# First feed-forward of a four-layer attention kernel: from all experts over all tokens to tokens gathered by chosen expert

## The chip, the cores and the metric

The kernel runs on the 8 cores of one Trainium2 chip. There are four batch rows; each is computed by two cores, which do the same work up to the middle of the kernel and then keep half of the tokens each. No core talks to another. The metric is the device time in microseconds of the slowest core. A profile is one execution; its rows below come from core 6, which had the longest span.

## The reference, cut to what matters

The kernel is four layers, each an attention followed by a feed-forward, with a layer norm ahead of each. The change is in the feed-forward of layer 0. Each token chooses one of 8 router outputs; index 7 has no routed expert, so such a token gets only the shared expert, which every token gets.

```
def _L0_ffn_ref(x, router_w, up_w, gate_w, down_w, shared_up_w, shared_gate_w, shared_down_w):
    probs = jax.nn.softmax(jnp.einsum('bsd,de->bse', x, router_w), axis=-1)
    topk_vals, topk_idx = jax.lax.top_k(probs, 2)
    top1_val, top1_idx = topk_vals[..., 0], topk_idx[..., 0]
    hid = jnp.einsum('bsd,edh->ebsh', x, up_w) * jax.nn.silu(jnp.einsum('bsd,edh->ebsh', x, gate_w))
    mask = (top1_idx[None] == jnp.arange(7)[:, None, None]).astype(x.dtype)
    routed = jnp.einsum('ebsh,ehd,ebs->bsd', hid, down_w, mask)
    shid = jnp.einsum('bsd,dh->bsh', x, shared_up_w) * jax.nn.silu(jnp.einsum('bsd,dh->bsh', x, shared_gate_w))
    return 2.0 * top1_val[..., None] * routed + jnp.einsum('bsh,hd->bsd', shid, shared_down_w)
```

Per core: 256 tokens, width 128, hidden width 512, 7 routed experts and the shared one, all in float32.

## The kernel before, in words

Each engine has one instruction list, written out by hand, and the lists wait for each other on semaphores only. The order on every engine is layer 0 attention, context projections for layer 1, feed-forward 0 (`f0_pe`, `f0_act`, `f0_dve`), layer 1 attention, feed-forward 1, a distance table, a dynamic-programming sweep on VectorE alone, and the later layers.

Feed-forward 0 starts with a layer norm (`ln_dve`, `ln_pool`, `ln_pe`, `ln_act_copy`), which leaves the tokens normalised as rows in `xn` and transposed in `xnT`. TensorE multiplies `xnT` with the router weights (L670); VectorE takes the largest logit and its index (L746 to L740), ScalarE the exponentials (L714), and VectorE writes a coefficient per token and expert into `coef`, 1.0 for the shared expert.

Then all 8 experts run over all 256 tokens. For each expert there are two halves of the hidden width. For each half TensorE does two gate and two up matmuls of 256 columns into a pair of PSUM banks (L700), ScalarE applies Silu to the gate bank (L722), VectorE multiplies with the up bank into `hid` (L767). A half later TensorE does the down matmuls, 8 per expert with 128 columns (L686), and VectorE adds the product times the coefficient to the residual `xb` (L785, two instructions per expert). The banks are doubled, so TensorE may be two halves ahead. The last L785 signals `x_done`, for which the next layer norm waits, and the SyncE queue too, which then loads the weights of a later feed-forward. Between the halves VectorE fits in work for other stages: `rope` for the keys of layer 1, `mask1_dve`, `tern_dve`, `small_dve`. ScalarE fits in `values_act` and `small_act`.

Feed-forward 1 has 16 experts with exactly 32 slots each. It already gathers: tokens are brought into slots by a matmul with a one-hot matrix (L908), and each expert's 32 slots are the stationary operand while its weights stream past, with four experts writing to four 32-partition strips of one bank (L926 up and gate, L952 down). Its assignment of weights to slots is fixed when the program is built. `keep_warm` (L296) is filler: matmuls of the identity with itself, to a bank that nobody reads.

The weights of feed-forward 0 lie in the SBUF buffers `f0g`, `f0u` (512 columns per expert) and `f0d` (4 x 128 columns per expert), loaded by the SyncE queue during layer 0 attention (`ld_f0`).

## Time and profile before

| | |
|---|---|
| Time, median of 3 runs | 340.74 us (339.98 to 341.62) |
| Time of the profiled execution | 340.58 us |
| Its span on the slowest core, core 6 | 338.8 us |
| Spans of the other cores | 335.2 to 338.0 us |
| TensorE matmul busy / VectorE busy | 233.5 us / 210.9 us |
| ScalarE busy / GpSimd busy | 98.2 us / 15.0 us |

The span runs from the first to the last instruction of a core; 1.78 us of the execution lie outside it. TensorE has matmul records and weight-load records ("PE", "PEld"); a float32 matmul leaves two of each. Times in rows are counted from the start of the span.

### The profile page before, as it was taken

How to read it: one execution, taken by the hardware profiler on the slowest of the kernel's cores; microseconds unless marked ns; L12 is line 12 of the kernel's file. 1: busy time of each engine (PE TensorE's matmuls, PEld its weight loads, DVE VectorE, ACT ScalarE, POOL GpSimd, SP SyncE). 2: the span in 40 equal slices, each digit the busy share in tenths (PEclk: the TensorE clock that was granted, in tenths of full speed). 3: DMA queues.
4: the chain of work that ended last, by engine and by line, in shares of the span. 5: the costliest groups of instructions: out<-in, count | busy, mean ns of one | idle time of the engine just before them, and what ended most of it. 6: DMA issues, size and time to landing. Idle time of an engine off the chain costs nothing.

```text
span 338.8 us, 5426 instructions; the slowest of 8 cores (335.2 to 338.8 us)
## 1 busy us (share of the span) xinstructions
PE 233.5 (69%) x1769; PEld 187.6 (55%) x1769; DVE 210.9 (62%) x1117; ACT 98.2 (29%) x289; POOL 15.0 (4%) x41
## 2 busy tenths in 40 slices
PE   4998999999999999998980000000080459899981
PEld 3675677889999966695870000000070218799850
DVE  0336762456334478555444799999999889454464
ACT  0328771332221299632340300000000000231470
POOL 1000000100000200001012000000000000000100
PEclk9999999999999999999996555555576557999997
DMA  6999999400000960000002110000010000000000
GB/s 171 319 311 265 285 330 304 120 0 2 0 2 0 261 238 2 2 1 2 2 15 26 13 10 1 1 0 1 17 24 1 0 2 1 0 3 2 0 3 8
DMA packets 16574, 23.23 MB, mean 69 GB/s; under 512 B 7513, under 2 KB 10209, under 8 KB 16162
## 3 DMA queue, kind: packets, MB, share of 16 engines
q1 hardware_dynamic: 15506, 22.82, 23.4%
q10 hardware_dynamic: 1040, 0.07, 0.4%
q8 instruction: 14, 0.23, 0.3%
q14 instruction: 14, 0.11, 0.1%
HBM read 22.21 MB, written 0.33 MB: 67 GB/s over the span
## 4 chain that ended last, share of the span: by engine, by line
PE 51%; DVE 29%; issue 8%; ACT 4%; DMA 4%; SPq 1%; POOL 1%; POOLq 0%; DVEq 0%; ACTq 0%
PE bank L296 9%; PE bank L700 7%; DVE arena L1194 7%; DVE best L1190 6%; DVE best L1184 5%; PE bank L686 4%; PE bank L394 4%; PE bank L368 4%; DVE arena L1365 3%; PE bank L595 3%; PE bank L1456 2%; PE bank L413 2%; PE bank L1467 2%; DMA arena<-w_wk 2%; DMA arena<-dist_at 2%
## 5 line engine op out<-in xcount | busy, mean ns | idle before, releaser
L296 PE MATMUL bank<-ident 128*128 128x128 f32 x392 | 54.2, 294 | 70.6 <-DVE arena L1194 68.8
L296 PEld LDWEIGHTS bank<-ident 128*128 128x128 f32 x392 | 50.8, 207 | 72.6 <-issue 69.8
L1184 DVE TENSOR_TENSOR best<-arena 64x16 f32<-64x16 f32 x158 | 26.6, 169 | 11.3 <-DMA arena<-dist_at 5.6
L700 PE MATMUL bank<-xnT,arena 128*128 128x256 f32 x128 | 29.2, 381 | 0.6 <-DVE work L767 0.6
L1194 DVE TENSOR_TENSOR_SCAN arena<-best,arena 64x17 f32<-64x17 f32 x158 | 29.3, 185 | 0.1
L700 PEld LDWEIGHTS bank<-xnT,arena 128*128 128x128 f32 x128 | 23.7, 190 | 3.9 <-DVE work L767 1.0
L1190 DVE STREAM_SHUFFLE best<-arena 64x1 f32<-64x1 f32 x156 | 22.3, 143 | 0.0
L767 DVE TENSOR_TENSOR work<-probs,bank 128x512 f32<-128x512 f32 x16 | 11.0, 688 | 18.0 <-ACT probs L722 17.8
L1352 PE MATMUL bank<-arena 64*64 64x256 bf16 x31 | 9.1, 416 | 17.0 <-DVE arena L1336 11.9
L368 PE MATMUL bank<-work 32*128 32x256 f32 (+1 forms) x160 | 20.2, 399 | 0.0
L1307 ACT COPY logit<-bank 32x256 f32<-32x256 f32 x1 | 0.4, 362 | 63.8 <-PE bank L1298 63.8
L289 POOL TENSOR_TENSOR rstd<-ve,neghalf 128x2 f32<-128x2 f32 (+1 forms) x8 | 5.2, 648 | 291.1 <-DVE ve L280 291.1
L394 PE MATMUL bank<-ident,probs 128*128 128x128 f32 x112 | 16.3, 281 | 2.4 <-ACT probs L470 1.8
L470 ACT ACTIVATE probs<-bank,nmx 128x256 f32<-128x256 f32 x32 | 15.0, 480 | 8.9 <-DVE nmx L520 8.9
L722 ACT ACTIVATE probs<-bank 128x512 f32<-128x512 f32 x16 | 9.6, 598 | 27.2 <-PE bank L700 27.1
L1365 DVE SCALAR_TENSOR_TENSOR arena<-arena,bank 64x256 bf16<-64x256 bf16 x31 | 14.6, 472 | 3.0 <-PE bank L1352 0.9
L394 PEld LDWEIGHTS bank<-ident,probs 128*128 128x128 f32 x112 | 12.0, 140 | 8.0 <-ACT probs L470 4.5
L1352 PEld LDWEIGHTS bank<-arena 64*64 64x64 bf16 x31 | 3.3, 144 | 23.0 <-issue 12.3
L686 PEld LDWEIGHTS bank<-arena,work 128*128 128x128 f32 x128 | 15.4, 192 | 0.4
L686 PE MATMUL bank<-arena,work 128*128 128x128 f32 x128 | 15.4, 275 | 0.0
L520 DVE TENSOR_REDUCE nmx<-bank 128x2 f32<-128x512 f32 x16 | 10.2, 686 | 7.5 <-PE bank L368 7.5
L470 ACT ACTIVATE probs<-logit,nmx 128x256 f32<-128x256 f32 x24 | 12.0, 502 | 9.9 <-DVE nmx L531 9.9
(286 smaller groups left out, 411.8 us busy)
## 6 DMA issues: line engine op xcount, KB each, us to landing
arena<-w_g SPq DMA_DIRECT2D x1, 2176.0 KB, 13.2
arena<-w_u SPq DMA_DIRECT2D x1, 2176.0 KB, 19.1
arena<-w_d SPq DMA_DIRECT2D x1, 2176.0 KB, 23.3
arena<-w_w SPq DMA_DIRECT2D x1, 2048.0 KB, 17.2
arena<-w_gate SPq DMA_DIRECT2D x1, 1792.0 KB, 12.9
arena<-w_up SPq DMA_DIRECT2D x1, 1792.0 KB, 18.8
arena<-w_wk SPq DMA_DIRECT2D x1, 512.0 KB, 6.3
arena<-w_wv SPq DMA_DIRECT2D x1, 512.0 KB, 7.3
```

Source lines behind the costliest of these rows:

```text
L296: pe.matmul(bk[:, 0:P], ident[:, :], ident[:, :], start=True, stop=True)
L368: last = pe.matmul(scores_at[u % 4][:, n * S:(n + 1) * S], qh, kh, start=True, stop=True)
L394: last = pe.transpose(bT[g % 2][:, (m * 2 + n) * P:(m * 2 + n + 1) * P], probs_at[g % ring][:, n * S + m * P:n * S + (m + 1) * P], ident[: ...
L470: last = act.activation(probs_at[u % ring][:, lo:hi], src, ACT.Exp, bias=nmx[:, 2 * u + n:2 * u + n + 1], scale=1.0 if wide else -1.0, acc ...
L686: last = pe.matmul(bO[e % 2][:, t * D:(t + 1) * D], hid[:, (e % 2) * 1024 + c * S + t * P:(e % 2) * 1024 + c * S + (t + 1) * P], f0d[:, (e ...
L700: last = pe.matmul(bk[n % 2][:, c * S:(c + 1) * S], wt[:, o:o + P], xnT[:, :], start=True, stop=True)
L767: dve.tensor_tensor(hid[:, o:o + 512], sil[:, n % 2, :], bT[n % 2][:, :], ALU.mult).then_inc(sm_["f0_hid"], 1)
L1184: dve.tensor_tensor(best[:, s % 2, 1:BW], cost3[:, s, 1:BW], cost3[:, s, 0:W], ALU.min).then_inc(sm_["best_ready"], 1)
L1190: dve.stream_shuffle(best[:, (s + LAG - 1) % 2, 0:1], cost3[:, s, W:BW], [LANES - 1, *range(LANES - 1)]).then_inc(sm_["best_ready"], 1)
L1194: dve.tensor_tensor_scan(cost3[:, s + 1, :], best[:, s % 2, :], dskew[:, s * BW:(s + 1) * BW], FAR, ALU.min, ALU.add).then_inc(sm_["forwar ...
L1352: pe.matmul(table_at(n), pick[:, s * Q:(s + 1) * Q], span_r[:, (SR - 1) % 2, 1:1 + S], start=True, stop=True) \
L1365: dve.scalar_tensor_tensor(out=hit, in0=own, scalar=jseg[:, s:s + 1], in1=table_at(n), op0=ALU.is_equal, op1=ALU.mult, accum_out=jseg[:, s ...
```

## The change

The shared expert still runs over all tokens, but ahead of the others (`shared_up`, `shared_down`). The routed experts run over tiles of 32 slots. Each expert gets as many tiles as its tokens fill, at most (256 + 7 x 31) / 32 = 14 in all; always 14 are computed, in four groups of four (the last has two).

1. Routing. VectorE writes a one-hot matrix of the choice; TensorE transposes it; a scan along the tokens gives each token its number within its expert; small matmuls add up how many tiles come ahead of an expert. The results are a slot number per token, `sel0` (a 256 x 448 one-hot), `back` (its transpose by group) and `tmap`, the expert of each tile as an integer.
2. Gather. Two matmuls of 448 columns with `sel0` bring the tokens into slots (`xs`).
3. Weights. `which` loads a tile's expert number from `tmap` into a register of the engine. The first tile of each group (0, 4, 8, 12) reads its weights in place, at an address computed from the register of TensorE. For the other 10 tiles the weights are first copied to a fixed place, 3 copies of 128 x 512 per tile: tiles 1, 5, 9 by GpSimd, 2, 6, 10 by ScalarE, 3, 7, 11, 13 by VectorE.
4. Per group: `up` (8 matmuls of 512 columns, four strips), Silu on ScalarE, product on VectorE, `turn` (4 transposes, since the hidden values now have slots as rows), a copy by ScalarE, `down` (16 matmuls of 128 columns, four strips), a copy by ScalarE, and `back_to` (2 matmuls of 128 columns, which accumulate the slots back to tokens over all groups). VectorE adds the result times the router's coefficient at the end, and the shared expert's earlier.

`rope` for the keys moves ahead of the router's logits on VectorE, `values_act` and `small_act` ahead of the exponentials on ScalarE, `mask1_dve` and `tern_dve` behind the last tile on VectorE. Two constants are loaded in addition, `tile_k` (128 x 172) and `iota_s` (one row of 448 spread to 128 partitions), in `ld_small`, ahead of the weights. Many semaphores of other stages are merged under one name with other counts, which moves no instruction; layer 1's filler writes to another bank.

The core of the diff, added lines:

```
+TILE = 32
+NT0 = (S + (E0 - 1) * (TILE - 1)) // TILE
+NS0 = NT0 * TILE
...
+        STAGED = [m for m in range(NT0) if m % 4]
+        BY_POOL, BY_ACT, BY_DVE = [1, 5, 9], [2, 6, 10], [3, 7, 11, 13]
...
+        def weights_of(m):
+            j = STAGED.index(m)
+            return [*up_ring[j % 7], down_ring[j % 6]]
+        def which(eng, m):
+            return eng.value_load(tmap[0:1, m:m + 1], min_val=0, max_val=E0 - 1)
+        def stage_up(eng, copy, m, e, done):
+            if STAGED.index(m) >= 7:
+                eng.wait_ge(sm_["f0_gu"], 2 + (STAGED[STAGED.index(m) - 7] // 4 + 1))
+            for wt, to in zip((f0g, f0u), weights_of(m)):
+                last = copy(to, wt[:, bass.ds(e * F0, F0)])
+            last.then_inc(done, 1)
+        def stage_down(eng, copy, m, e, done):
+            j = STAGED.index(m)
+            if j >= 6:
+                eng.wait_ge(sm_["f0_down"], 1 + (STAGED[j - 6] // 4 + 1))
+            elif j >= 4:
+                eng.wait_ge(sm_["f0_down"], 1)
+            copy(weights_of(m)[2], f0d[:, bass.ds(e * (4 * D), 4 * D)]).then_inc(done, 1)
...
+        def f0_pool(pool):
+            pool.wait_ge(sm_["f0_route"], TILES)
+            for m in BY_POOL:
+                e = which(pool, m)
+                if m == 9:
+                    pool.wait_ge(sm_["aa_full"], 1)
+                stage_up(pool, pool.tensor_copy, m, e, sm_["f0_copyP"])
+                stage_down(pool, pool.tensor_copy, m, e, sm_["f0_copyP"])
...
+            shared_up(0)
+            shared_up(1)
+            pe.wait_ge(sm_["f0_route"], PICKED)
+            for t in range(T):
+                last = pe.transpose(bLN[0:8, t * P:(t + 1) * P], picked[:, t * 8:(t + 1) * 8], ident[:, :])
+            last.then_inc(sm_["f0_routed"], 1)
+            shared_up(2)
+            pe.wait_ge(sm_["f0_route"], COUNTED)
+            for n, before in enumerate((below, upto)):
+                last = pe.matmul(bLN[0:8, 288 + n:289 + n], before, count, start=True, stop=True)
+            last.then_inc(sm_["f0_routed"], 1)
+            shared_up(3)
+            pe.wait_ge(sm_["f0_route"], PLACED)
+            for t in range(T):
+                pe.matmul(bLN[:, 290 + t:291 + t], place[:, t * P:(t + 1) * P], routed_of[:, 0:1], start=True, stop=True)
+            pe.matmul(bLN[0:1, 296:312], routed_of[:, 0:1], ends, start=True, stop=True) \
+                .then_inc(sm_["f0_routed"], 1)
+            pe.matmul(bY[:, 0:S], routed_of[:, :], place, start=True, stop=True)
+            small_pe(pe)
+            pe.wait_ge(sm_["p1_dve"], 1)
+            keep_warm(pe, bO[1], 4)
+            pe.wait_ge(sm_["p1_act"], 1)
+            for t in range(T):
+                pe.wait_ge(sm_["f0_route"], SELECT + t)
+                last = pe.matmul(bO[0][:, 0:NS0], xn[:, t * D:(t + 1) * D], sel0[:, t * NS0:(t + 1) * NS0],
+                                 start=t == 0, stop=t == T - 1)
+            last.then_inc(sm_["f0_gath"], 1)
+            keep_warm(pe, bO[1], 5)
+            pe.wait_ge(sm_["f0_route"], TILES)
+            expert = []
+            def up(g):
+                tiles = range(4 * g, min(4 * g + 4, NT0))
+                expert.append(which(pe, 4 * g))
+                if g == 0:
+                    pe.wait_ge(sm_["f0_xg"], 1)
+                pe.wait_ge(sm_["f0_hid"], g + 1)
+                for m in tiles[1:]:
+                    staged(pe, m, "up")
+                for n, (wt, bk) in enumerate(((f0g, bS), (f0u, bT))):
+                    for m in tiles:
+                        r = TILE * (m % 4)
+                        rhs = weights_of(m)[n] if m % 4 else wt[:, bass.ds(expert[g] * F0, F0)]
+                        last = pe.matmul(bk[g % 2][r:r + TILE, :], xs[:, m * TILE:(m + 1) * TILE], rhs,
+                                         start=True, stop=True)
+                last.then_inc(sm_["f0_gu"], 1)
...
+            up(0)
+            shared_down()
+            up(1)
+            for g in range(G0):
+                turn(g)
+                if g + 2 < G0:
+                    up(g + 2)
+                if g:
+                    down(g - 1)
+                if g > 1:
+                    back_to(g - 2)
+            down(G0 - 1)
+            back_to(G0 - 2)
+            back_to(G0 - 1)
...
             ln_act_copy(act, 1)
...
+            act.wait_ge(sm_["p1_full"], 2)
+            values_act(act, 1).then_inc(sm_["p1_act"], 1)
+            small_act(act)
+            act.wait_ge(sm_["f0_route"], LARGEST)
             for t in range(T):
                 last = act.activation(slot[:, 8 * t:8 * t + 8], lg[:, 8 * t:8 * t + 8], ACT.Exp,
                                       bias=nmz[:, t:t + 1], accum_out=sm[:, t:t + 1])
             last.then_inc(sm_["f0_prob"], 1)
...
+            silu(0, P)
+            silu(1, P)
+            done = sm_["f0_copyA"]
+            act.wait_ge(sm_["f0_route"], TILES)
+            e2 = which(act, 2)
+            stage_up(act, act.copy, 2, e2, done)
+            act.wait_ge(sm_["f0_gath"], 1)
+            act.copy(xs, bO[0][:, 0:NS0]).then_inc(sm_["f0_xg"], 1)
+            stage_down(act, act.copy, 2, e2, done)
+            e6 = which(act, 6)
+            stage_up(act, act.copy, 6, e6, done)
+            silu(2, P)
+            stage_down(act, act.copy, 6, e6, done)
+            silu(3, P)
+            e10 = which(act, 10)
+            stage_up(act, act.copy, 10, e10, done)
+            turned_copy(0)
+            silu(4, rows_of(2))
+            turned_copy(1)
+            out_copy(0)
+            silu(5, rows_of(3))
+            stage_down(act, act.copy, 10, e10, done)
+            turned_copy(2)
+            out_copy(1)
+            turned_copy(3)
+            out_copy(2)
+            out_copy(3)
...
+            rope(dve, link, kT, bO[1], 2, 1)
             dve.wait_ge(sm_["f0_logit"], 1)
...
+            dve.wait_ge(sm_["ld_small"], 16 * 7)
             link(dve.tensor_copy(lg[:, 0:T * 8], bLN[:, 256:256 + T * 8]))
             top_values(dve, link, E0)
...
+            dve.tensor_scalar(nmz[:, 0:T], v8[:, 0:T * 8:8], -1.0, None, ALU.mult).then_inc(sm_["f0_route"], 1)
             top_index(dve, link, E0)
+            dve.tensor_tensor(v3(picked, 8), iota8[:, :].unsqueeze(1).to_broadcast([P, T, 8]),
+                              ixf[:, 0:T * 8:8].unsqueeze(2).to_broadcast([P, T, 8]),
+                              ALU.is_equal).then_inc(sm_["f0_route"], 1)
...
+            dve.wait_ge(sm_["f0_routed"], 1)
+            link(dve.tensor_tensor_scan(nth, ones[0:8, 0:S], bLN[0:8, 0:S], 0.0, ALU.mult, ALU.add))
+            dve.scalar_tensor_tensor(out=top[0:8, 8:16], in0=first_of, scalar=nth[:, S - 1:S], in1=ones[0:8, 0:8],
+                                     op0=ALU.is_lt, op1=ALU.mult, accum_out=count).then_inc(sm_["f0_route"], 1)
+            hidden(0, hid_s[:, 0:512], P)
+            dve.wait_ge(sm_["f0_routed"], 2)
+            link(dve.tensor_copy(top[0:8, 2:4], bLN[0:8, 288:290]))
+            dve.tensor_scalar(ends, tile_of, top[0:8, 3:4], None, ALU.is_ge).then_inc(sm_["f0_route"], 1)
+            dve.scalar_tensor_tensor(out=place, in0=nth, scalar=top[0:8, 2:3], in1=bLN[0:8, 0:S], op0=ALU.add,
+                                     op1=ALU.mult).then_inc(sm_["f0_route"], 1)
+            dve.wait_ge(sm_["f0_routed"], 3)
+            link(dve.tensor_copy(slot[:, 16:16 + T], bLN[:, 290:290 + T]))
+            for t in range(T):
+                dve.tensor_scalar(sel0[:, t * NS0:(t + 1) * NS0], iota_s[:, 0:NS0], slot[:, 16 + t:17 + t], None,
+                                  ALU.is_equal).then_inc(sm_["f0_route"], 1)
+            dve.tensor_copy(tmap[:, :], bLN[0:1, 296:312]).then_inc(sm_["f0_route"], 1)
+            hidden(1, hid_s[:, 512:1024], P)
+            done = sm_["f0_copyD"]
+            dve.wait_ge(sm_["f0_route"], TILES)
+            e3 = which(dve, 3)
+            stage_up(dve, dve.tensor_copy, 3, e3, done)
+            stage_down(dve, dve.tensor_copy, 3, e3, done)
+            dve.wait_ge(sm_["aa_full"], 1)
+            for g in range(G0):
+                n = rows_of(g)
+                dve.tensor_scalar(back[0:n, g * S:(g + 1) * S], bY[0:n, 0:S], pcol[0:n, g:g + 1], None,
+                                  ALU.is_equal).then_inc(sm_["f0_route"], 1)
+            small_dve(dve, link)
             dve.wait_ge(sm_["f0_prob"], 1)
             link(dve.reciprocal(sm[:, 2:4], sm[:, 0:2]))
             link(dve.tensor_scalar(sm[:, 4:6], sm[:, 2:4], 2.0, None, ALU.mult))
...
+            e7 = which(dve, 7)
+            stage_up(dve, dve.tensor_copy, 7, e7, done)
+            tile_hidden(0)
+            add_shared()
+            stage_down(dve, dve.tensor_copy, 7, e7, done)
+            e11, e13 = which(dve, 11), which(dve, 13)
+            stage_up(dve, dve.tensor_copy, 11, e11, done)
+            tile_hidden(1)
+            stage_up(dve, dve.tensor_copy, 13, e13, done)
+            tile_hidden(2)
+            stage_down(dve, dve.tensor_copy, 11, e11, done)
+            tile_hidden(3)
+            stage_down(dve, dve.tensor_copy, 13, e13, done)
+            mask1_dve(dve, link)
+            tern_dve(dve, link)
+            dve.wait_ge(sm_["f0_acc"], 1)
             for t in range(T):
...
+                dve.wait_ge(sm_["f0_y"], t + 1)
+                v = xb[:, t * D:(t + 1) * D]
+                last = dve.scalar_tensor_tensor(out=v, in0=y_routed[t], scalar=sm[:, 4 + t:5 + t], in1=v,
+                                                op0=ALU.mult, op1=ALU.add)
+                if t < T - 1:
+                    first_tile.append(link.mark(last))
+            last.then_inc(sm_["x_done"], 1)
...
+                 (tile_k[:, :], w["tile_k"]), (iota_s[:, 0:NS0], w["iota_s"].to_broadcast([P, NS0])))
...
             pool.memset(V[:, 0:1024], 0.0).then_inc(sm_["v_zero"], 1)
+            f0_pool(pool)
             ln_pool(pool, 2)
```

Not shown: `shared_up(c)` is two matmuls of 256 columns for a quarter of the shared hidden width (`c` odd signals `f0_gu`); `shared_down` is the 8 down matmuls of the shared expert (signals `f0_down`); `turn(g)` waits for `f0_hid` g + 3 and, for g of 2 and more, for `f0_hTc` g - 1; `back_to(g)` waits for `f0_eout` g + 1; `silu(n)` waits for `f0_gu` n + 1; `turned_copy(g)` for `f0_hT` g + 1 and, for g of 2 and more, `f0_down` g; `out_copy(g)` for `f0_down` g + 2 and signals `f0_eout`; `tile_hidden(g)` is the product for group g, of 512 columns, after `f0_silu` g + 3; `add_shared` is two additions to `xb` (signals `f0_acc`); `staged` waits for the copies of a tile.

## Rows read from the trace of the kernel before

**Rows 1.** The page: the slowest core's span.

```profile
span 338.8 us, 5426 instructions; the slowest of 8 cores (335.2 to 338.8 us)
```

**Rows 2.** Windows table: window, length, busy us (instructions) by engine, granted clock, DMA share, GB/s.

```profile
63.80:68.50 4.70, 4.16 (x22) 3.40 (x21) 2.59 (x15) 3.06 (x8) 0.00 (x0) 1.00 0.04 12
68.50:107.80 39.30, 39.24 (x247) 36.35 (x248) 17.81 (x42) 9.43 (x20) 0.00 (x0) 1.00 0.00 1
...
142.00:168.00 26.00, 24.81 (x271) 20.43 (x270) 13.35 (x37) 9.29 (x16) 2.08 (x6) 1.00 0.01 2
```

**Rows 3.** Who waited for whom, 60 to 112 us: total us, times, longest.

```profile
ACT probs L722 <- PE bank L700: 27.1, 15, 3.4
DVE work L767 <- ACT probs L722: 17.8, 12, 2.2
```

**Rows 4.** In order of time, feed-forward 0: start us, us, engine, line, x count, idle before.

```profile
64.44 0.17 DVE L746 COPY lg<-bank 128x16 f32<-128x16 f32 x1 [2.01 <-PE bank L670]
...
65.13 0.30 ACT L714 ACTIVATE slot<-lg,nmz 128x8 f32<-128x8 f32 x1 [1.39 <-DVE nmz L748]
...
65.40 0.17 DVE L740 CAST ixf<-ix 128x16 f32<-128x16 uint32 x1
...
65.82 1.28 ACT L722 ACT_TABLE_LOAD   x1
...
67.12 0.60 ACT L722 ACTIVATE probs<-bank 128x512 f32<-128x512 f32 x1
...
107.78 0.61 DVE L785 SCALAR_TENSOR_TENSOR xb<-bank,coef,xb 128x128 f32<-128x128 f32 x2 [1.18 <-PE bank L686]
```

**Rows 5.** Groups by line, 60 to 108.4 us: busy us, mean ns, idle before.

```profile
L700 PE MATMUL bank<-xnT,arena 128*128 128x256 f32 x128 | 29.2, 381 | 0.6 <-DVE work L767 0.6
...
L686 PE MATMUL bank<-arena,work 128*128 128x128 f32 x128 | 15.4, 275 | 0.0
...
L767 DVE TENSOR_TENSOR work<-probs,bank 128x512 f32<-128x512 f32 x16 | 11.0, 688 | 18.0 <-ACT probs L722 17.8
...
L845 DVE TENSOR_SCALAR mbig<-m 128x512 f32<-128x512 uint8 x1 | 0.4, 422 | 0.0
```

**Rows 6.** In order of time, feed-forward 1.

```profile
148.15 0.39 PE L887 MATMUL bank<-ident,coef 128*16 128x128 f32 x2
...
152.73 0.68 DVE L1014 TENSOR_TENSOR_SCAN work<-ones,work 16x256 f32<-16x256 f32 x1
...
158.48 3.66 PE L926 MATMUL bank<-arena,work 128*32 128x256 f32 x64
...
164.34 2.02 PE L952 MATMUL bank<-arena,work 128*32 128x128 f32 x64
```

**Rows 7.** GpSimd groups by line and shape, whole span.

```profile
L1436 POOL TENSOR_SCALAR bias<-m 128x256 f32<-128x256 int32 x1 | 1.1, 1085 | 12.6 <-DVE work L1031 12.6
...
L1692 POOL MEMSET work<- 128x1024 f32 x1 | 1.0, 952 | 0.0
...
L1687 POOL CAST identb<-ident 128x128 bf16<-128x128 f32 x1 | 0.3, 291 | 0.1
```

**Rows 8.** ScalarE group by line, after 108.3 us.

```profile
L1132 ACT COPY arena<-pack 64x2686 f32<-64x2686 f32 x1 | 2.4, 2446 | 0.0
```

**Rows 9.** SyncE queue in order of time: one DMA issue.

```profile
33.40 0.43 SPq L1632 DMA_DIRECT2D sinT<-w_sinT  x1
```

**Rows 10.** DMA issues by line: KB each, us from issue to landing.

```profile
dist_at<-arena SPq DMA_DIRECT2D x2, 128.0 KB, 1.8
```

**Rows 11.** Windows table where the clock rises and falls.

```profile
248.00:249.00 1.00, 1.00 (x7) 1.00 (x6) 0.92 (x10) 0.00 (x0) 0.00 (x0) 0.50 0.11 23
249.00:250.00 1.00, 1.00 (x9) 1.00 (x9) 0.90 (x9) 0.00 (x0) 0.00 (x0) 0.82 0.10 20
...
254.00:255.00 1.00, 0.46 (x2) 0.00 (x0) 1.00 (x2) 0.36 (x1) 0.00 (x0) 1.00 0.05 11
...
256.00:257.00 1.00, 0.00 (x0) 0.00 (x0) 0.93 (x3) 0.00 (x0) 0.00 (x0) 0.59 0.00 0
```

278 lines of the change are left out of this document (165 added, 113 removed).

## The prediction, made before the changed kernel was run

> **What bounds the kernel now.** I read the windows table first, then the waits, then the instructions in order of time, and last the groups by line for prices. The span is 338.8 us [rows 1]; the profiled execution took 340.58 us, so 1.78 us lie outside it, and that execution is 0.16 us under the median of the three runs, 340.74. Two runs of this kernel that differ by under 0.5% (1.7 us) can't be told apart.
>
> From 68.5 to 107.8 us TensorE is busy 39.24 of 39.30 us at granted clock 1.00 (2.4 GHz), VectorE 17.8 and ScalarE 9.4 [rows 2]. The waits say the same: ScalarE's Silu waits 27.1 us for the L700 matmuls, and VectorE's product 17.8 us for Silu, which is the same wait handed on [rows 3]. So the stage is bound by the number of matmul columns. 64 matmuls of 256 columns at L700 take 29.2 us, 0.456 each; 64 of 128 columns at L686 take 15.4 us, 0.24 each [rows 5] (a float32 matmul leaves two records, so the counts of 128 are halved). The stage begins with the logits at 64.44 and ends at 107.78 + 0.61 = 108.39, when `x_done` is signalled [rows 4]. All that follows waits for `x_done`, so what matters is the new time of that signal.
>
> **What TensorE sheds.** Of 44.6 us of matmuls the shared eighth stays (5.6 us), 39 us go. In their place come, at the prices of feed-forward 1, which has the same shape: there 32 matmuls of 256 columns in four strips take 3.66 us, that is eight sets of four at 0.457 each, no more than one full matmul at L700; and 32 of 128 columns take 2.02 us, 0.25 a set [rows 5, 6]. An `up` is two sets of 512 columns, 4 x 0.457 = 1.83 us; a `down` four sets, 1.01 us. For addresses computed in a register I add 0.12 us to each; the trace has no such matmul, the low end is nothing. The gather is two matmuls of 448 columns, 1.6 us. Four groups of up, down, `turn` (0.5 us: two transposes take 0.39 with their pipeline [rows 6]) and `back_to` (2 x 0.24) come to 4 x 4.06 = 16.2 us. TensorE would be busy some 26 us instead of 44. It won't be busy all the time, so the sum has to follow the chain of waits.
>
> **The chain, step by step.** Times are on the clock of the trace before. A signal costs about 0.05 us to another engine, and a matmul's result 0.2 us more.
>
> 1. Routing. The index is ready at 65.57 [rows 4]; the one-hot adds 0.25, but TensorE is in the second quarter of `shared_up` until 66.07. Transposes and their result: 66.45. The scan costs 0.69 (0.68 for 16 x 256 [rows 6]), the count 0.3: 67.44. VectorE then waits for Silu of the shared expert, which can't end before 67.72, since the table load takes 1.28 us [rows 4], and its product takes 0.69 [rows 5]: 68.47. Three small instructions and the slot numbers: 69.3. TensorE's small matmuls and result: 69.8. A copy, two selections of 128 x 448 at 0.41 (0.42 for a single-source 128 x 512 at L845 [rows 5]) and the copy of `tmap`: 71.0.
> 2. First copies. Register load on every engine, 0.6; GpSimd copies tile 1's gate and up. Its price isn't in the trace. A 128 x 128 cast takes 0.291 us, a memset of 1024 columns 0.952, a tensor-scalar of 256 columns 1.085 [rows 7]. With 0.1 fixed, 512 columns cost 0.87 by the cast, which is the nearest (a plain one-source operation on float32), 0.5 by the memset, 2.17 by the tensor-scalar. 71.03 + 0.6 + 1.74 = 73.4. ScalarE reaches the same point with 0.6 + two copies at 0.60 + 0.53 for `xs`: a 128 x 512 activation takes 0.60 [rows 4]; 0.47 by the slope of the long copy, 2446 ns for 2686 columns [rows 8].
> 3. TensorE: up(0) 1.95, shared down 8 x 0.24 = 1.92, register load 0.6, up(1) 1.95: 79.84. The copies for tiles 5, 6 and 7 are ready at 76.6, 75.8 and 77.2 and wait for nobody.
> 4. ScalarE is in line for too much: Silu of group 1 to 80.69, then register load and two copies for tile 10: 82.49. up(2) waits for these, TensorE idles from `turn(0)` on, about 1.6 us.
> 5. TensorE again, without a gap: up(2) 1.95, turn 0.5, load 0.6, up(3) 1.95, down(0) 1.13, turn 0.5, down(1) 1.13, back 0.48, turn 0.5, down(2) 1.13, back 0.48, down(3) 1.13, back 0.48: 94.50. The last copy out and the last `back_to`: 95.08. Result and VectorE's two additions, 0.25 + 0.61 [rows 4]: 95.9.
>
> The sum: 108.39 - 95.9 = 12.5 us. 340.58 - 12.5 = 328.1, and 328.2 against the median.
>
> **The register load.** `which` has no row. It is an instruction of the sequencer, so the nearest row is the issue of a DMA, 0.43 us [rows 9]; I add 0.17 for the check of its bounds. The low end is nothing, the high end the landing of a small DMA, 1.8 us [rows 10]. Four loads lie on the chain (GpSimd's first, TensorE's second and fourth, ScalarE's third), so with nothing the signal comes at 93.8 (326.0 us), with 1.8 at 100.7 (333.0).
>
> The Trainium skill, in Runtime: NRT & Kernel Launch, section Instruction fetch mechanics, has a register load from HBM at about 200 ns per register. By that figure, an estimate, the same sum would be 4 x 0.4 = 1.6 us less, 326.6; no row here shows such a load.
>
> **Moves that cost nothing, and their cover.** `rope` (three instructions of half L767's columns, under 0.5 us each, 1.4) moves into VectorE's idle 2.01 us ahead of the logits [rows 4]; uncovered it would delay routing by up to 1.4. `values_act` and `small_act` (four small copies and a 128 x 512 square of 0.6, 1.2 in all) move into ScalarE's idle 1.39 us ahead of L714 [rows 4]; if the square needed its own table, twice 1.28. `mask1_dve` and `tern_dve` (0.42 and 0.69 for the mask [rows 5], five small ones at some 0.23, 2.3 in all) come after tile 13's last copy at 90.9 and end at 93.3, with 2 us to spare before the final additions; faster matmuls would make them the end. GpSimd's next layer norm is queued behind its copies; these end at 89.8, and the layer norm is wanted at 96.7. The two added DMAs (0.3 MB, a microsecond of traffic) push back the loads behind them; those of layer 1 are issued by 33.4 us [rows 9], nearly 30 us before their first use in this stage. The 4 MB that wait for `x_done` start 12 us sooner, when the DMA share is 0.00 [rows 2], and are wanted only by the third feed-forward. Merged semaphores move nothing.
>
> **Rivals.**
> - *GpSimd and VectorE block each other.* VectorE's copies of tile 3 fall on GpSimd's of tile 1, and so again for 5 and 7. If each GpSimd copy waits out one of 0.41 us, up(0) starts 0.8 later and up(1) at 77.9 still finds its copies: 96.7, 329.0 us. If GpSimd copies at the 2.17 us end, all three groups wait for it: the chain gives 103.6, 335.8 us. For the first: the Trainium skill, SBUF — State Buffer, section Who interferes with whom, says a VectorE copy in a two-port mode locks the ports it shares with GpSimd, so that one of the two stands still. What the trace before shows can't decide it, as GpSimd copies nothing beside VectorE there.
> - *Register loads at the dear end*: 333.0, as above.
> - *The clock falls.* It is full in all of feed-forward 0 and 1 [rows 2]. It falls between 256 and 257 us, when TensorE, half idle before, stopped within 254 to 255, and it is back only during 249 to 250 after a second of full work at half speed [rows 11]. The longest gap I get is 1.6 us with dense work on both sides, the routing (66 to 73 us) is 70% busy. A fall at up(2) would double 3 us of work: +3, 331. If it stayed low from 73 us on, the 17 us on the chain would double: 113, 345.
> - *The strips don't overlap* (the slower side). In feed-forward 1 all addresses are fixed. If a matmul with an address from a register keeps the other three strips from running beside it, an `up` costs 8 x 0.91 = 7.3 instead of 1.95 and a `down` 16 x 0.24 = 3.8 instead of 1.13. With both, 3.5 groups' worth adds 28 us: 124, 356. If only the one tile stands apart, an up gains 1.8 and a down 1.0: about +10, 106, 338. It turns into a loss where `up` and `down` together cost more than 3.5 us above my price.
>
> **How the numbers follow.** As summed, with small shifts of the unknown prices: 0.62, range 325.5 to 331. Ports or dear GpSimd copies 0.13 (329 to 336). Dear register loads 0.08 (331 to 333). Clock 0.08 (331 to 345). Strips 0.09 (338 to 356). The range 324.5 to 335.5 leaves out the upper half of the clock, the strips and part of GpSimd, and about 0.03 below. Slower by over 0.5% (above 342.4) needs all strips or the long clock fall: 0.06. Within 0.5%: 0.03. Faster: 0.91.
>
> **What the profile after would show.** `x_done` (the final two additions) near 95.9. Up matmuls of 512 columns in about 1.95 us per group, four groups, with a gap of 1.6 us before the third and none after it. The first of them near 73.4 on GpSimd's second copy. GpSimd copies at 0.87, VectorE's at 0.41, ScalarE's at 0.60. Granted clock 1.00 up to `x_done`. Everything after it unchanged but shifted. Wrong would be: ups of 4 us or more, the first one after 76, a clock of 0.50 in the stage, or VectorE still at `tern_dve` when the last `back_to` is done.

## The result, and the profile after

The changed kernel took 329.1 us (median of 10 runs) against 340.05 us (10 runs) beside it: ratio 0.9675, 95% interval 0.9652 to 0.9697, so 11.0 us less. In a second comparison the ratio was 0.9667 (0.9646 to 0.9687). Forecast were 328.2 us and 12.5 us less. What bounds the stage and what TensorE sheds were as forecast, but the agreement within 0.9 us hides larger errors in both directions.

The profiled execution took 334.0 us. In it cores 4 and 5 ran at a lower clock than the rest in the later stages, so their spans say nothing of the change; I read core 6, the core of the rows before.

The cores of the changed kernel:

```profile
core 2: 326.1 us, clock 0.828
...
core 5: 332.2 us, clock 0.807
core 6: 327.0 us, clock 0.834
core 7: 326.8 us, clock 0.824
```

Core 6 was at 338.8 [rows 1]. Its windows (length, busy us of PE, PEld, DVE, ACT, POOL, then the granted clock) answer to [rows 2]. The bounds are not the same: before, 4.7 us of routing and 39.3 us of nothing but matmuls; now 7 us of routing and 25 us behind it.

```profile
64.00:71.00 7.00, 6.43 (x39) 4.77 (x39) 4.75 (x22) 3.60 (x8) 0.00 (x0) 1.00 0.35 84
71.00:75.00 4.00, 4.00 (x14) 2.36 (x13) 3.54 (x7) 1.19 (x3) 3.28 (x5) 0.57 0.00 0
75.00:96.00 21.00, 19.36 (x228) 11.69 (x228) 10.28 (x29) 9.41 (x20) 2.69 (x5) 1.00 0.01 2
```

The row to look at is the second: from 71 to 75 us TensorE is recorded as busy all the time, and its granted clock is 0.57. In the kernel before it was 1.00 throughout this stage.

The waits of the same stretch, answering to [rows 3] (total us, times, longest):

```profile
DVE work L967 <- ACT probs L894: 4.5, 5, 2.9
...
ACT probs L894 <- PE bank L817: 4.0, 3, 1.9
...
DVE xb L1039 <- PE bank L857: 2.0, 1, 2.0
...
PE bank L817 <- DVE arena L707: 1.6, 1, 1.6
```

An "up" is from here on the set of gate and up matmuls of one group (L817). The 27.1 us for which Silu waited for matmuls are down to 4.0, and TensorE now waits once, 1.6 us, for copied weights (L707). In order of time, answering to [rows 4]:

```profile
64.16 0.17 DVE L957 COPY lg<-bank 128x16 f32<-128x16 f32 x1 [0.77 <-PE bank L749]
...
66.20 0.67 DVE L971 TENSOR_TENSOR_SCAN work<-ones,bank 8x256 f32<-8x256 f32 x1 [0.70 <-PE bank L777]
...
67.46 0.69 DVE L967 TENSOR_TENSOR work<-probs,bank 128x512 f32<-128x512 f32 x1 [0.33 <-ACT probs L894]
...
69.86 0.82 DVE L985 TENSOR_SCALAR work<-iota_s,slot 128x448 f32<-128x448 f32 x2
...
70.59 0.15 DVE L987 CAST tmap<-bank 1x16 int32<-1x16 f32 x1
...
71.72 0.61 POOL L707 COPY arena<-arena 128x512 f32 x1 [9.72 <-DVE tmap L987]
```

and TensorE from there on:

```profile
70.65 1.27 PE L306 MATMUL bank<-ident 128*128 128x128 f32 x8
71.71 3.19 PE L797 MATMUL bank<-work,xn 128*128 128x448 f32 x4
74.70 1.40 PE L306 MATMUL bank<-ident 128*128 128x128 f32 x10
76.03 1.92 PE L817 MATMUL bank<-arena,work 128*32 x16
77.88 2.05 PE L769 MATMUL bank<-arena,work 128*128 128x128 f32 x16
79.86 0.62 PE L817 MATMUL bank<-arena,work 128*32 x2
...
81.72 0.66 PE L832 MATMUL bank<-ident,work 128*128 128x128 f32 x4
84.01 0.61 PE L817 MATMUL bank<-arena,work 128*32 x1 [1.64 <-DVE arena L707]
```

The last line of the stage:

```profile
95.68 0.61 DVE L1039 SCALAR_TENSOR_TENSOR xb<-bank,sm,xb 128x128 f32<-128x128 f32 x2 [1.97 <-PE bank L857]
```

So `x_done` is at 96.29, 32.13 us after the start of the logits' copy; before it was 43.95 us after it [rows 4]. From there to the end are 230.7 us on core 6, before 230.4: what follows is only shifted.

Against the forecast, in us after the logits' copy (forecast: from its own steps):

| stretch | forecast | core 6 |
|---|---|---|
| logits to `tmap` | 6.56 | 6.58 |
| logits to first up | 8.98 | 11.87 |
| first up to second, start to start | 4.47 | 3.83 |
| end of second up to start of third | 2.71 | 2.23 |
| start of third up to `x_done` | 13.35 | 12.28 |
| logits to `x_done` | 31.46 | 32.13 |

The first up is 2.9 us late; 2.2 us come back later. Two of the prediction's four signs of being wrong have shown: the first up came after 76 (76.03), and the granted clock was 0.50 in the stage. Two causes can make the first up late. Theory A: the clock falls during routing, so that the four records of the gather (L797) take 3.2 us instead of 1.6, and the fillers around it are dearer than I took them. Theory B: the register loads and the first copies hold it. The other cores show that the fall isn't an accident of core 6. It is on all eight, at differing times; core 7 has a second one, which begins just behind the gap ahead of the third up (`x_done` 33.92 us after the logits, and 33.87 on core 0 with the same second fall):

```profile
68.00:69.00 1.00, 1.00 (x7) 1.00 (x8) 0.87 (x3) 0.00 (x0) 0.00 (x0) 0.68 0.04 11
69.00:70.00 1.00, 1.00 (x7) 1.00 (x6) 0.66 (x1) 0.82 (x2) 0.75 (x2) 0.50 0.00 0
81.00:82.00 1.00, 0.32 (x4) 0.16 (x8) 0.35 (x2) 0.64 (x2) 0.00 (x0) 1.00 0.00 0
82.00:83.00 1.00, 1.00 (x8) 0.22 (x4) 0.00 (x0) 0.00 (x0) 0.00 (x0) 0.51 0.06 16
```

### The profile page after: what moved, and what is told of

The parts are those of the page before. It is cut to its first block, busy times and chain, and to the rows that moved or that the text cites. A ratio compares the mean times of both kernels' runs of the same rounds, so it can differ in the third digit from the quotient of the medians.

```text
span 332.2 us, 5559 instructions; the slowest of 8 cores (325.8 to 332.2 us)
## 1 busy us (share of the span) xinstructions
PE 228.6 (69%) x1781; PEld 175.4 (53%) x1781; DVE 209.9 (63%) x1119; ACT 100.5 (30%) x297; POOL 20.9 (6%) x50
## 4 chain that ended last, share of the span: by engine, by line
PE 50%; DVE 30%; issue 8%; ACT 4%; DMA 4%; SPq 2%; POOL 1%; POOLq 0%; DVEq 0%; ACTq 0%
PE bank L306 11%; DVE arena L1446 7%; DVE best L1442 6%; DVE best L1436 5%; PE bank L404 4%; PE bank L378 4%; DVE arena L1617 4%; PE bank L605 3%; PE bank L1719 3%; PE bank L1708 3%; PE bank L817 2%; PE bank L423 2%; DMA arena<-w_wk 2%; SPq L1406 2%; ACT probs L480 1%
## 5 line engine op out<-in xcount | busy, mean ns | idle before, releaser
L306 PE MATMUL bank<-ident 128*128 128x128 f32 x410 | 60.9, 308 | 69.3 <-DVE arena L1446 67.5
L306 PEld LDWEIGHTS bank<-ident 128*128 128x128 f32 x410 | 57.0, 220 | 72.4 <-issue 69.5
L378 PEld LDWEIGHTS bank<-work 32*128 32x128 f32 (+1 forms) x160 | 12.7, 188 | 3.9 <-issue 1.9
L480 ACT ACTIVATE arena<-arena,nmx 128x256 f32<-128x256 f32 x24 | 12.0, 503 | 0.6 <-DVE nmx L541 0.6
L1640 ACT COPY arena<-arena 32x256 f32<-32x256 f32 x4 | 1.6, 404 | 32.7 <-DVE arena L1629 32.7
L1719 PE MATMUL bank<-arena,work 128*128 128x128 f32 x64 | 9.8, 309 | 0.1
L1708 PE MATMUL bank<-xnT,arena 128*128 128x128 f32 x64 | 9.7, 310 | 0.0
L319 ACT COPY xnT<-bank 128x256 f32<-128x256 f32 (+1 forms) x6 | 2.0, 337 | 25.5 <-PE bank L312 25.5
```

The costliest lines, as they stand in the source:

```text
L306: pe.matmul(bk[:, 0:P], ident[:, :], ident[:, :], start=True, stop=True)
L378: last = pe.matmul(scores_at[u % 4][:, n * S:(n + 1) * S], qh, kh, start=True, stop=True)
L480: last = act.activation(probs_at[u % ring][:, lo:hi], src, ACT.Exp, bias=nmx[:, 2 * u + n:2 * u + n + 1], scale=1.0 if wide else -1.0, acc ...
L1708: last = pe.matmul(bk[:, (c % 2) * P:(c % 2 + 1) * P], f2u[:, o:o + P], xnT[:, 0:P], start=True, stop=True)
L1719: last = pe.matmul(bO[e % 2][:, 0:D], hid[:, o:o + P], f2d[:, (e * 4 + c) * D:(e * 4 + c + 1) * D], start=c == 0, stop=c == 3)
```

## The experiments

Each is an edit of the changed kernel. "After the logits" means after the start of the copy of the logits on the same core. A fall is a stretch between the logits and `x_done` with the granted clock at 0.50; it is counted on the eight cores of one profiled execution. A short one is over by 10.9 us after the logits, a long one only at 12.6 or later. First up and `x_done` are given for cores without a fall / with one short fall, where there are such (in the row without filler: with any fall); a long fall adds another 1.6 us to `x_done`, a second one 1.8.

The first four versions below were timed beside a kernel before of 343.72 us (342.71 to 346.92), against 340.05 in the first comparison. All four ratios came out 0.005 to 0.010 below what theory A gives, also where the traces bear theory A out, so I read the traces and not the ratios.

| kernel | cores with a fall | first up | gap before third up | `x_done` after logits |
|---|---|---|---|---|
| changed | 8 of 8 | - / 11.87 | 2.23 | - / 32.13 |
| no filler at the gather | 4 of 8 | 9.47 / 9.47 to 10.39 | 2.22 | 30.35 to 30.51 / 30.66 to 32.27 |
| constants for loads | 7 of 8 | 10.18 / 11.87 | 1.95 | 30.26 / 31.86 |
| nothing copied | 6 of 8 | 10.18 / 11.86 | 0.52 | 28.73 / 30.42 |
| more filler, small_pe moved | 0 of 8 | 10.37 | 2.23 | 30.77 |
| four fillers only | 0 of 8 | 10.59 | 2.23 | 30.86 |
| ScalarE's order | 7 of 8 | 10.18 / 11.87 | 0.75 | 28.96 / 30.64 |
| product later | 2 of 8 | 9.70 / 11.37 | 2.23 | 29.97 / 31.65 |
| GpSimd copies nothing | 8 of 8 | - / 11.83 to 11.88 | 2.08 to 2.24 | - / 31.95 to 32.15 |
| three edits | 0 of 8, twice | 9.26 | 0.52 | 28.40 |
| and tile 7 earlier | 0 of 8 | 9.25 | 0.73 | 28.03 |

### More filler in the routing

```diff
+            pe.wait_ge(sm_["p1_dve"], 1)
+            keep_warm(pe, bO[1], 4)
             pe.wait_ge(sm_["f0_route"], PLACED)
...
-            small_pe(pe)
-            pe.wait_ge(sm_["p1_dve"], 1)
-            keep_warm(pe, bO[1], 4)
+            keep_warm(pe, bO[1], 3)
             pe.wait_ge(sm_["p1_act"], 1)
...
+            small_pe(pe)
             keep_warm(pe, bO[1], 5)
```

> More dense filler in the routing stretch: four fillers before the wait for the slots, three instead of four behind the transposed slots, and the two one-column matmuls of small_pe moved behind the gather. Theory A (the first up is late because TensorE's granted clock falls to 0.50 during routing, so the four gather records take 3.2 us instead of 1.6): the clock stays 1.00 from the logits to the first up, the gather takes 1.6 us, the first up starts 1.0 to 1.6 us earlier after the logits (10.3 to 10.9 instead of 11.9), and the whole is about 1.3 us shorter, ratio to before near 0.964. Theory B (the register loads and first copies set the first up): the gather may be faster, the first up still starts 11.9 us after the logits, ratio 0.9675 as it was.

The clock stayed at 1.00 on all eight cores, though the added fillers made the selections 0.42 us later (6.94 instead of 6.52). TensorE on core 6:

```profile
66.53 1.05 PE L306 MATMUL bank<-ident 128*128 128x128 f32 x8
67.52 0.60 PE L789 MATMUL bank<-tile_k,work 8*128 8x1 f32 x4
...
69.57 1.67 PE L797 MATMUL bank<-work,xn 128*128 128x448 f32 x4
...
72.73 1.92 PE L818 MATMUL bank<-arena,work 128*32 x16
```

The gather takes 1.67 us instead of 3.19, the first up starts at 72.73 - 62.36 = 10.37 us after the logits, `x_done` is 30.77 us after them, 1.3 us less than on the best core of the changed kernel. Theory A holds, B falls: copies and register loads let the first up start 1.5 us sooner. The ratio was 0.9555 (0.9482 to 0.9628), where near 0.964 was expected; the interval is wider than the effect.

### Four fillers and nothing else

The first two added lines of the edit above.

> The changed kernel with one thing added: four filler matmuls ahead of the wait for the slots. Theory A (what lets the clock fall is the stretch of small matmuls from the slots on, with an idle 0.4 us ahead of it): no core, or at most two of eight, shows a granted clock under 0.97 between the logits and the first up; a core without a fall starts its first up at 10.19 + 0.42 = 10.6 us after the logits. Rival (the gaps and small matmuls behind the slots are enough by themselves, and in the all-at-once versions it was the fillers behind the transposed slots and the moved one-column matmuls): the clock falls on at least six of eight cores, first up at 11.9 to 13.5.

No core of eight had a fall; first up at 10.59, `x_done` at 30.86. Four more fillers, some 1.0 us of TensorE's time, 0.42 of them on the chain, end a loss of 1.7 to 3.3 us. The gaps and small matmuls behind the slots are the same as in the changed kernel, so they are not enough by themselves: what happens ahead of them, where TensorE had been idle 0.41 us, decides. What each part adds, the idle time and the matmuls of one to sixteen columns, is not taken apart.

### No filler around the gather

```diff
-            keep_warm(pe, bO[1], 4)
             pe.wait_ge(sm_["p1_act"], 1)
...
             last.then_inc(sm_["f0_gath"], 1)
-            keep_warm(pe, bO[1], 5)
```

> The two groups of filler matmuls around the gather (4 and 5) are left out. Theory A (fillers cost 0.24 us each and the first four stand on the chain): the gather starts 0.9 to 1.0 us earlier, at the selections; but TensorE is then idle between gather and up, so the clock is low at least as long as before and the gather takes about 3.2 us; the first up comes 0.5 to 1.0 us earlier if the clock is back in time, or its first microseconds run at half speed and the gain is lost: total between 0.9650 and 0.9720. Theory B (copies set the first up): up(0) starts when the copies of tile 1 and 2 are done, no change, 0.9675.

Both of theory A's cases came true, on different cores of one execution. Core 0 without a fall, then core 1 with one:

```profile
69.10 1.75 PE L796 MATMUL bank<-work,xn 128*128 128x448 f32 x4
72.07 1.92 PE L815 MATMUL bank<-arena,work 128*32 x16 [1.22 <-DVE arena L707]
```

```profile
70.19 2.05 PE L796 MATMUL bank<-work,xn 128*128 128x448 f32 x4
73.17 3.64 PE L815 MATMUL bank<-arena,work 128*32 x16 [0.92 <-DVE arena L707]
```

The same up takes 1.92 and 3.64 us. The gather starts at the selections, 6.50, where it was 7.47 at best: the four fillers cost 0.97, as theory A says. And theory B has a share: the first up came no earlier than 9.47, so of the 0.97 us it gained only 0.7 (10.18 is the figure of cores without a fall in the next two versions). The copies that it then waits for, on core 0:

```profile
70.17 1.36 POOL L707 COPY arena<-arena 128x512 f32 x2 [9.72 <-DVE tmap L985]
70.24 1.56 DVE L707 COPY arena<-arena 128x512 f32 x2 [0.46 <-issue]
...
71.13 0.52 ACT L916 COPY work<-bank 128x448 f32<-128x448 f32 x1
```

GpSimd is done at 71.53, which is 8.93 after the logits, ScalarE with `xs` at 71.65, VectorE at 71.80, and the up starts 0.27 later. `x_done` kept little of the 0.7 us: 30.35, where an estimate for the changed kernel without a fall is 30.44 (32.13 less the 1.69 between 10.18 and 11.87 at the first up), since the second up then started 4.45 instead of 3.83 us after the first, with VectorE's copies of tile 7 named as its releaser. I had expected the fall on every core; it came on four. The ratio, 0.9554 (0.9492 to 0.9616), lies under the expected 0.9650 to 0.9720.

### No register loads

```diff
-            return eng.value_load(tmap[0:1, m:m + 1], min_val=0, max_val=E0 - 1)
+            return (m // 2) % E0
```

> All register loads are left out: the tiles use a fixed expert each (m // 2), so the routed output is that of other experts; the number and shape of all instructions stay. Theory A (register loads are hidden behind queued work except the first ones, which end before the gather does): the first up starts within 0.2 us of where it did, the total changes by under 0.5 us, ratio 0.966 to 0.968. Theory C (my prediction: four loads of 0.6 us on the chain): 2.4 us less, ratio near 0.960. ScalarE's load before tile 10 is the one that should show: the gap before the third up would shrink by 0.1 to 0.9 us.

With one short fall the first up starts at 11.87 as before, and `x_done` comes at 31.86 instead of 32.13. All loads together cost the chain 0.27 us, all of it in the gap ahead of the third up. My 2.4 us of loads on the chain fall. What a waiting engine pays is seen beside it: ScalarE and GpSimd start their first copies 0.04 and 0.07 us after `tmap` is ready, and with the load it was 0.90 and 0.98. The one core without a fall gives the price of a fall: first up 10.18, `x_done` 30.26, so a short fall costs 1.6 to 1.7 us. The ratio, 0.9606 (0.9527 to 0.9686), can't tell the two expectations apart; the traces do.

### Nothing copied

Tiles 1, 2, 3, 5, 6, 7, 9, 10, 11 and 13 read `f0g`, `f0u` and `f0d` at the fixed expert m // 2, and all copies are left out, and with them the register loads of VectorE, ScalarE and GpSimd. The matmuls' operands follow (not shown).

```diff
-        BY_POOL, BY_ACT, BY_DVE = [1, 5, 9], [2, 6, 10], [3, 7, 11, 13]
+        BY_POOL, BY_ACT, BY_DVE = [], [], []
...
-                expert.append(which(pe, 4 * g))
+                for m in tiles:
+                    if m not in BY_POOL + BY_ACT + BY_DVE:
+                        expert[m] = m // 2 if m % 4 else which(pe, m)
```

> All ten copied tiles are read in place at a fixed expert (m // 2) instead of being copied by GpSimd, ScalarE and VectorE; tiles 0, 4, 8, 12 are read in place by register as before. The output of the copied tiles is that of other experts. Theory A (what bounds the stage after routing is TensorE plus the one gap before the third up, which comes from ScalarE's line): the first up starts no earlier than the gather and its fillers allow, under 0.5 us gained there; the gap of 1.6 us before the third up is gone; total 1.5 to 2.2 us less than the changed kernel, ratio 0.961 to 0.963. Theory B (copies set the first up too, and the port contention of GpSimd and VectorE reaches the chain): the first up starts over 1 us earlier, ratio under 0.959.

The first up is where it was, 11.84 to 11.86 with one short fall, 10.18 without. The gap ahead of the third up shrinks from 2.23 to 0.52, which is `turn`; `x_done` at 30.42 instead of 32.13. So the thirty copies and their loads cost the chain 1.7 us in one place. The traces bear out theory A. The ratio, 0.9513 (0.9467 to 0.9559), lies where theory B put it and not at A's 0.961 to 0.963, but B's first up over 1 us earlier did not come.

### ScalarE's order

```diff
-        ACT_ORDER = [(2, "up"), (2, "down"), (6, "up"), (6, "down"), (10, "up"), (10, "down")]
+        ACT_ORDER = [(2, "up"), (2, "down"), (6, "up"), (10, "up"), (6, "down"), (10, "down")]
...
             silu(2, P)
-            stage_down(act, act.copy, 6, e6, done)
-            silu(3, P)
             e10 = which(act, 10)
             stage_up(act, act.copy, 10, e10, done)
+            silu(3, P)
+            stage_down(act, act.copy, 6, e6, done)
```

> ScalarE copies tile 10's gate and up before Silu of group 1 instead of after it, and tile 6's down weights after it. Theory A (ScalarE's line is what holds the third up): the gap before the third up (2.23 us from the end of the second, 0.5 of it the turn) closes to about 0.6, what is left being VectorE's copies of tile 11; x_done 1.5 us earlier after the logits than in the changed kernel on a core with as many falls of the clock (30.6 instead of 32.1 with one fall during routing), and the second fall of the clock, 20 us after the logits on two cores, is gone. Theory B (VectorE's copies of tile 11, which the trace names as the releaser, hold it): gap and time unchanged within 0.3 us.

The gap became 0.75 us, `x_done` 30.64 with one short fall and 28.96 on the core without: 1.5 us earlier, as expected. Core 6, from the `turn` on:

```profile
80.88 0.66 PE L832 MATMUL bank<-ident,work 128*128 128x128 f32 x4
81.01 0.60 ACT L894 ACTIVATE probs<-bank 128x512 f32<-128x512 f32 x1 [2.05 <-PE bank L817]
...
81.69 0.61 PE L817 MATMUL bank<-arena,work 128*32 x1 [0.15 <-issue]
```

In the changed kernel the third up, at 84.01, has VectorE named as its releaser. VectorE's and ScalarE's copies there, for tile 11 and tile 10:

```profile
81.50 0.76 DVE L707 COPY arena<-arena 128x512 f32 x2 [0.70 <-issue]
```

```profile
82.51 1.14 ACT L707 COPY arena<-arena 128x512 f32 x2
```

VectorE was done at 82.26, ScalarE at 83.65, just ahead of 84.01. Moving ScalarE's alone closes the gap: the releaser a row names can be the wrong one of several. The version without register loads agrees. There the row names ScalarE (core 7), and the up starts while VectorE's copies for tile 13 still run:

```profile
83.40 0.59 PE L817 MATMUL bank<-arena,work 128*32 128x512 f32 x1 [1.36 <-ACT arena L707]
```

No core had a second fall. That is weak evidence for the theory, since two other versions with a gap of 2 us, without register loads and without GpSimd's copies, had none either. The ratio, 0.964 (0.950 to 0.978), is too wide to add anything.

### The product behind the slot arithmetic

```diff
-            hidden(0, hid_s[:, 0:512], P)
-
             dve.wait_ge(sm_["f0_routed"], 2)
...
                                      op1=ALU.mult).then_inc(sm_["f0_route"], 1)
+            hidden(0, hid_s[:, 0:512], P)
```

> VectorE's first product of the shared expert (0.69 us) moves from ahead of the slot arithmetic to behind it. Theory A (my step 1: the product and the Silu with its table load stand on the routing chain): the selections end 0.4 to 0.6 us earlier after the logits (6.0 instead of 6.52); of that the gather gains what the fillers leave, about 0.4, on a core without a fall of the clock; on a core with one, the fall decides. Theory B: TensorE's third and fourth quarters of the shared up (1.1 us each) hold the slots' matmuls, so that the selections end where they did.

Selections at 6.05 instead of 6.52, first up at 9.70 instead of 10.18 without a fall: 0.5 us. TensorE's idle 0.41 us ahead of the slots is gone, and the fall was rarer, on 2 cores of 8. That it still came on two says that this idle time isn't the whole cause. There is no ratio for this version.

### GpSimd copies nothing

Tiles 1, 5 and 9 read in place at the fixed expert m // 2.

> GpSimd copies nothing: tiles 1, 5 and 9 are read in place at a fixed expert (m // 2), so their output is that of other experts. Theory A (GpSimd and VectorE do hold each other, but off the chain): VectorE's first two copies of tile 3 fall from 1.56 to 0.76 us, the first up and x_done do not move by more than 0.3 us on cores with the same falls of the clock (11.9 and 32.1). Theory B (blocking reaches the chain): x_done at least 0.8 us earlier.

VectorE's first copies, core 5:

```profile
71.19 0.76 DVE L707 COPY arena<-arena 128x512 f32 x2 [0.46 <-issue]
71.87 0.42 DVE L717 COPY logit<-arena 128x512 f32 x1
```

0.76 us for two and 0.42 for one; beside GpSimd it was 1.56 and 0.83. GpSimd's own take 0.80 to 0.88 beside VectorE and 0.61 alone. The two do hold each other. `x_done`, 32.10 to 32.13 before the edit, came at 31.95 to 31.98 on four cores with one short fall and at 32.15 on the two others: off the chain but for 0.15 us at most. In this version the fillers and the fall hold the first up; without filler and without a fall it waits for the copies of tile 3, as shown above.

### All three edits, and one more

Filler (one ahead of the slots, three behind the transposed slots, `small_pe` and three behind the gather), ScalarE's order, and the product.

> All three at once: filler in the routing stretch (one before the slots, three behind the transposed slots, small_pe and three behind the gather), ScalarE's tile 10 ahead of Silu of group 1, VectorE's first product behind the slot arithmetic. Theory A: the clock stays at 1.00 on all cores, the first up starts 8.9 us after the logits instead of 11.9 to 13.5, the gap before the third up is 0.6 us, x_done comes 28 to 28.5 us after the logits instead of 32.1 to 33.9, and the whole is 3.5 to 5 us shorter than the changed kernel: ratio to before 0.953 to 0.958 where that one has 0.9675. Rival: VectorE's or GpSimd's copies are next in line and hold the first or third up, so that only half of it comes: 29.5 to 30 and 0.960.

> The changed kernel itself once more, unchanged, on the chip of the versions beside it. Both theories: ratio to before 0.9675 as in the first comparison, x_done 32.1 us after the logits with one fall of the clock on most cores, 30.5 on a core without one, 33.7 to 33.9 on one with a long or a second fall.

> The three edits at once, once more, beside the changed kernel: the first time its profile had x_done 28.4 us after the logits on all eight cores, against 32.1 to 33.9. Theory A (all that is behind x_done is only shifted): the whole is 3.7 to 5.5 us shorter than the changed kernel, ratio to before 0.953 to 0.957. Rival (the slowest core of a run is set by something else, such as the arrival of the other cores' work or the later stages' clock): under 2 us of it arrives, 0.962 or more.

The clock stayed at 1.00 on all cores, `x_done` at 28.38 to 28.43 in both executions, within the expected 28 to 28.5; the first up came at 9.26, not at 8.9. There is no ratio from the first time. The second time, beside the changed kernel again (0.9667, 0.9646 to 0.9687; clock fallen on 8 cores, `x_done` 32.10 to 33.92), it had 325.35 us and ratio 0.9537 (0.9518 to 0.9557), 4.1 us below the changed kernel's 329.42. The gain in `x_done`, 3.7 us and more, reaches the end. One part of the rival came true: VectorE's copies of tile 7 now hold the second up.

```profile
77.10 0.62 PE L818 MATMUL bank<-arena,work 128*32 x2 [0.51 <-DVE mbig L707]
```

So the last version puts them first:

```diff
+            e7 = which(dve, 7)
+            stage_up(dve, dve.tensor_copy, 7, e7, done)
             small_dve(dve, link)
...
-            e7 = which(dve, 7)
-            stage_up(dve, dve.tensor_copy, 7, e7, done)
             tile_hidden(0)
```

> As the all-at-once version, with VectorE's copies of tile 7 moved ahead of the two reciprocals and scales, which closes the 0.5 us for which the second up waits for them. Expected: second up 4.0 us after the start of the first instead of 4.4, x_done 27.9 instead of 28.4 us after the logits, 0.4 us (0.001 of the ratio) below the version without it. Rival: ScalarE's or GpSimd's copies are next in line, and nothing moves.

Second up at 13.09 instead of 13.67 us after the logits, 3.83 after the first; `x_done` at 28.03, where 27.9 was expected: of 0.6 us gained 0.2 went back in the gap ahead of the third up. 324.89 us, ratio 0.9518 (0.9497 to 0.9540), the fastest of all, though its interval overlaps that of the version without the last edit.

## Why the prediction was right, and where it wasn't

**The bound and what TensorE sheds: right.** The stage was bound by matmul columns, and the saving is the change of this chain, 43.95 to 32.13 us. An `up` took 1.92 us (forecast 1.95), the shared down 2.0 (1.92), and matmuls with an address from a register run beside the other strips at no cost that shows: the up is 1.92 with registers and with constants. The slower rival, strips that don't overlap, falls.

**Step 1, routing: right to 0.02 us** for `tmap` (6.58 after the logits against 6.56), with the product waiting for Silu, as said. That this wait was worth something is shown by the product's move: 0.5 us.

**Step 2, the first up: wrong, 2.9 us late, and for a reason that the step doesn't have.** It was to follow GpSimd's second copy at 73.4. That copy ended at 73.08, as forecast within 0.1 when both are counted from the logits, and TensorE was not there. Three terms were missing or too small. First, the copies: without filler and fall the first up came at 9.47 instead of 8.98, 0.5 us. VectorE's copies for tile 3, priced at 0.41 each, took 0.8 beside GpSimd and were the last to end, 0.27 behind GpSimd's, and the up started 0.27 behind them where 0.05 was taken for a signal. The rival on the ports put its share at 0.8; here it is 0.15, as ScalarE's `xs` ends only that much before VectorE. Second, the fillers: I had no term for the nine of them and gave no reason. They take 0.24 us each, the gather starts 0.95 us behind the selections, and the first up at 10.18 instead of 9.47: 0.7 us. Third, the clock: 1.7 us for a short fall, 3.3 for a long one. The rival on the clock had this cause at +3, but I put the fall at the third up and took a routing that is 70% busy for safe. TensorE was recorded as busy 13.43 of the 14 us from 64 to 78, and the clock fell on every core; the second fall, on two cores of eight, is the one that I had described. I had also read the clock's return from too short a stretch: before the rise at 249 us in the kernel before, TensorE was recorded as busy 1.00 from 246 on, while I read off only the last microsecond.

**Register loads: wrong in their place on the chain.** 0.6 each, four on the chain, 2.4 us; without any of them the chain is 0.27 us shorter. A load isn't cheap where it stands alone: `tmap` is ready at 70.74, ScalarE's first copy starts at 71.64 and GpSimd's at 71.72, 0.9 to 1.0 us. But the first ones are covered by the gather, the fillers and the fall, and those of TensorE cost nothing: from the first up to the second, and from the third to `x_done`, the times are the same within 0.01 us with loads and with constants. My price was too low for ScalarE and GpSimd and near for VectorE. The low end of this rival doesn't add up either: four loads of 0.6 less than 95.9 are 93.5, not 93.8. By the Trainium skill, Runtime: NRT & Kernel Launch, section Instruction fetch mechanics, a register load from HBM is about 200 ns; the loads here are of another kind (from the array `tmap` on the core) and took some 0.5 us on VectorE and 0.9 on the two others, so the measurement decides.

**Step 4, the gap ahead of the third up: right,** in cause (ScalarE's line with Silu of group 1 ahead of tile 10) and in TensorE's idle time (1.64 us, forecast 1.6). Two experiments show the cause. The whole stretch from the end of the second up was 0.5 us shorter than forecast, 2.23 against 2.71.

**Step 5: 13.35 forecast, 12.28 measured.** 0.6 of it is the load that isn't on the chain. The remaining 0.5 is not taken apart further.

**The ports: a rival that happened, at most 0.15 us at `x_done` in this kernel.** The Trainium skill, SBUF — State Buffer, section Who interferes with whom, says that a VectorE copy in a two-port mode locks the ports that it shares with GpSimd; the trace agrees: 0.42 us alone, 0.83 beside GpSimd. GpSimd's copy, forecast at 0.87, takes 0.80 to 0.88 beside VectorE, 0.61 alone, so I had the right number for another reason. In the version without filler the first up waits for these copies, so they are near the chain. The dear end of GpSimd's price was also mis-added: with 0.1 fixed the tensor-scalar gives 2.07, not 2.17.

**Moves at no cost: right.** The mask and `tern` end at 93.71 (forecast 93.3), VectorE then waits 1.97 us. GpSimd and the queues don't show up.

**The sum.** Late copies and their signal +0.5 (9.47 - 8.98), fillers +0.7 (10.18 - 9.47), clock +1.7 (11.87 - 10.18), the three loads behind the first up -1.5 (1.8 forecast, 0.27 measured), and -0.7 not taken apart, most of it behind the third up: +0.7 us on core 6, which is 32.13 - 31.46. The forecast comes out near by luck, because what the first up lost (2.9) and what the loads and the smaller terms gave back (2.2) nearly cancel. Where TensorE's busy time is added up ("some 26 us"), the terms named come to 23.4; the chain doesn't use that figure.

The time of a run fell by 11.0 us where core 6 saved 11.8. The time is that of the slowest core, and two things differ between cores: the logits come 60.6 to 64.4 us after the start in the kernel before, and the falls put 32.1 to 33.9 us between logits and `x_done`. In the second profile of the changed kernel (328.62 us) the slowest core, 326.8 us, has late logits (63.83) and a short fall, and one with early logits (61.71) and a long fall ends only 0.2 us before it. The three runs of the kernel before differ by 1.6 us among themselves, twice what is missing. What the 0.8 us is made of stays open.

## What to carry to other kernels

Where dense matmuls are exchanged for a chain of small ones, count not only the time of the chain but also what TensorE's clock does with it: "busy" in a profile includes matmuls of one column. Read the granted clock in windows of one microsecond on every core; a fall cost 1.7 to 3.3 us here, and some 1.0 us of filler in the right place took it away. After such an exchange the order of copies on the helping engines can become the bound, as it did here: look for the engine that ends last, not for the one that the wait names. A forecast that meets the total should still be compared stretch by stretch.

## What the hardware showed that I had not expected

- Granted clock 0.50 with TensorE recorded busy 1.00 of the window (core 6, 72 to 74 us), behind a routing in which TensorE was recorded as busy 6.43 of 7 us, part of it with matmuls of one to sixteen columns (0.61 us for four records of one column). The fall in the routing begins between 5.8 and 7.8 us after the logits, at another time on each core, and one program had cores with no, a short and a long fall.
- A 128-column float32 filler costs 0.24 us; four of them 0.97 us on the chain.
- A value read into a register delays a waiting engine by some 0.5 us (VectorE) to 0.9 us (GpSimd, ScalarE), and by nothing that shows on TensorE, which had earlier matmuls to work on.
- One copy of 128 x 512 float32: VectorE 0.42 us, GpSimd 0.61, ScalarE 0.62; VectorE and GpSimd together 0.83 and 0.80 to 0.88.
